# Four graph layers on one core: the contexts of the message phase as three passes of high and low parts, with a new order of all engines in that cycle

**Profiler page.** How to read it: one execution, slowest core, us unless ns; L and a number is a source line. 1 busy time by engine, 2 the same in 40 slices (tenths; PEclk the granted TensorE clock), 3 DMA queues, 4 the chain that set the end, 5 groups by cost and what they waited for, 6 DMA issues and landing times. The chain is left out here.

```text
span 3136.1 us, 80979 instructions
## 1 busy us (share of the span) xinstructions
PE 3042.7 (97%) x27200; PEld 2788.2 (89%) x27200; DVE 2426.7 (77%) x5046; ACT 1642.9 (52%) x5686; POOL 1067.9 (34%) x1097
## 2 busy tenths in 40 slices
PE   8999999998999999999999999999999979999998
PEld 7999999987999999999988999999999869999997
DVE  6888888885887888778876777777777757887876
ACT  5777777773333233323333333333333348888887
POOL 3333333322444443444343222222222224444433
PEclk9999999998999999999999999999999989999999
DMA  4111111102011101110112111111111111111110
GB/s 145 42 47 40 42 47 40 42 27 93 29 40 39 40 29 40 38 40 28 40 41 65 49 50 50 50 50 50 50 50 49 37 38 55 52 51 50 52 54 33
DMA packets 145230, 149.21 MB, mean 48 GB/s; under 512 B 9744, under 2 KB 142736, under 8 KB 145168
## 3 DMA queue, kind: packets, MB, share of 16 engines
q1 hardware_dynamic: 145168, 148.42, 15.1%
HBM read 98.05 MB, written 50.33 MB: 47 GB/s over the span
## 5 line engine op out<-in xcount | busy, mean ns | idle before, releaser
L850 ACT ACTIVATE l_probs<-l_s,l_s_shift 128x128 f32<-128x128 f32 x1536 | 593.5, 398 | 3.9 <-DVE l_s_shift L1005 3.7
L857 ACT ACTIVATE l_probsT<-l_back 128x512 f32<-128x512 f32 x384 | 216.8, 599 | 173.5 <-PE l_back L692 173.4
L850 ACT ACTIVATION_READ_ACCUMULATOR l_probs<-l_s,l_s_shift 128x1 f32 x1536 | 303.6, 198 | 0.0
L111 PE MATMUL second_ring<-graph_weight_hi,second_hT_hi 128*128 128x384 f32 x768 | 282.5, 368 | 0.3 <-DVE second_hT_lo L1625 0.3
L111 PE MATMUL first_ring<-graph_weight_hi,first_hT_hi 128*128 128x384 f32 x768 | 267.2, 348 | 1.1 <-DVE first_hr L1680 0.8
L996 DVE TENSOR_TENSOR l_s<-l_SO,l_bias 128x1536 f32<-128x1536 f32 x128 | 225.0, 1757 | 53.5 <-PE l_SO L683 41.2
L113 PE MATMUL first_ring<-graph_weight_hi,first_hT_lo 128*128 128x384 f32 x768 | 258.5, 337 | 0.0
L113 PE MATMUL second_ring<-graph_weight_hi,second_hT_lo 128*128 128x384 f32 x768 | 258.2, 336 | 0.0
L112 PE MATMUL first_ring<-graph_weight_lo,first_hT_hi 128*128 128x384 f32 x768 | 258.0, 336 | 0.0
L112 PE MATMUL second_ring<-graph_weight_lo,second_hT_hi 128*128 128x384 f32 x768 | 257.8, 336 | 0.0
L1822 POOL TENSOR_SCALAR second_t<-second_t 128x768 f32<-128x768 f32 x63 | 174.8, 2774 | 236.9 <-DVE second_t L1772 236.9
(11 more groups left out here) (222 smaller groups left out, 9474.5 us busy)
## 6 DMA issues: line engine op xcount, KB each, us to landing
x_mid<-x SPq DMA_DIRECT2D x96, 384.0 KB, 2.5
x<-x_mid SPq DMA_DIRECT2D x96, 384.0 KB, 3.2
x<-in_x SPq DMA_DIRECT2D x32, 384.0 KB, 3.2
out<-x SPq DMA_DIRECT2D x32, 384.0 KB, 2.5
l_adj<-in_adj SPq DMA_DIRECT2D x64, 128.0 KB, 2.9
first_adj<-in_adj SPq DMA_DIRECT2D x64, 128.0 KB, 2.4
second_adj<-in_adj SPq DMA_DIRECT2D x64, 128.0 KB, 2.1
first_adjT<-in_adjT SPq DMA_DIRECT2D x32, 128.0 KB, 2.5
```

What stands on the lines that cost most here:

```text
L111: nc.tensor.matmul(out, lh, rh, start=c == 0, stop=False)
L850: ins = nc.scalar.activation(probs[:, g, r, c, :], s[:, g, r, c, :], ACT.Exp, bias=s_shift[:, g, r, c:c + 1], accum_out=s_sum[:, g, c, r:r ...
L857: nc.scalar.activation(probsT[:, g, c].rearrange("p r k -> p (r k)"), back[slot][:, :], ACT.Copy).then_inc(back_free[slot].sem, 1)
```

**Timings so far.**

| | before |
|---|---|
| median of 3 runs | 3136.93 us (3136.27 to 3138.19) |
| the profiled execution | 3137.97 us, its span 3136.1 us |
| granted TensorE clock, mean | 0.989 |
| PE busy | 3042.7 us (97%), 27200 instructions |
| PEld busy | 2788.2 us (89%) |
| DVE busy | 2426.7 us (77%), 5046 instructions |
| ACT busy | 1642.9 us (52%), 5686 instructions |
| POOL busy | 1067.9 us (34%), 1097 instructions |

**Computes.**

```python
h = jnp.maximum(_layernorm(x, axis=-1), 0.0)
x = x + _L2_gnn_ref(h, adj, ...)

def _L2_gnn_ref(hidden_state, adjacency_matrix, W_left, W_right, W_lin, b_lin, ln_a, ln_b):
    temper = float(np.sqrt(H))                       # H = 384
    adj_tri = jnp.triu(adj, k=1)
    diag_mask = jnp.triu(adj, k=0) - adj_tri
    for l in range(L):                               # L = 2
        m_left = jnp.einsum('bsh,oh->bso', h, W_left[l])
        m_right = jnp.einsum('bsh,oh->bso', h, W_right[l])
        u_left = jnp.einsum('bih,bjh->bij', h, m_left) / temper
        u_right = jnp.einsum('bih,bjh->bij', h, m_right) / temper
        u = u_left * adj_tri + u_left * diag_mask + u_right * jnp.swapaxes(adj_tri, 1, 2)
        delta_exp_u = jnp.exp(u) * adj
        attention = delta_exp_u / (jnp.sum(delta_exp_u, axis=2, keepdims=True) + 1e-10)
        h_lin = jnp.einsum('bsh,oh->bso', h, W_lin[l]) + b_lin[l]
        ctx = jnp.matmul(attention, h_lin)
        h = jax.nn.relu(_layer_norm(ctx, ln_a[l], ln_b[l]))
    return h
```

**Modification.** A context is now three fp32r matmuls: high weights with high linear, high with low, low with high, each of 386 columns. ScalarE makes the high parts of `delta` and `lin` by a copy, VectorE the low part of `delta`, GpSimd the low part of `lin`. The order of `cycle_2` changes on all four engines, as do the start and the end of the phase to match.

```diff
-        self.lin = sb("lin", [P, G, D + 1])
+        self.lin_f = sb("lin", [P, G, D])
+        self.lin = Split(sb("lin_hi", [P, G, D + 2], F32R), sb("lin_lo", [P, G, D + 2], F32R))
+        self.E = Split(sb("delta_hi", [P, G, P], F32R), sb("delta_lo", [P, G, P], F32R))
...
-            pe.wait_ge(self.E_ready.sem, at(self.E_ready, k, 1))
-        n = 6 + g
-        pe.wait_ge(self.free[n % 2].sem, at(self.free[n % 2], k, n // 2 + 1))
+            pe.wait_ge(self.E_lo_ready.sem, at(self.E_lo_ready, k, 1))
+        pe.wait_ge(self.lin_lo_ready.sem, at(self.lin_lo_ready, k, g + 1))
         pe.wait_ge(self.ctx_free.sem, at(self.ctx_free, k, g))
-        nc.tensor.matmul(self.ctx[:, 0:D + 1], self.E[:, g, :], self.lin[:, g, :], start=True, stop=True
-                         ).then_inc(self.ctx_full.sem, 1)
+        product(nc, self.ctx[:, 0:D + 2], [(self.E_split.hi[:, g, :], self.E_split.lo[:, g, :])],
+                [(self.lin.hi[:, g, :], self.lin.lo[:, g, :])]).then_inc(self.ctx_full.sem, 1)
...
+    def act_high_lin(self, act, k, g):
+        n = 6 + g
+        act.wait_ge(self.free[n % 2].sem, at(self.free[n % 2], k, n // 2 + 1))
+        self.nc.scalar.activation(self.lin.hi[:, g, 0:D], self.lin_f[:, g, :], ACT.Copy).then_inc(self.lin_hi_ready.sem, 1)
+    def act_high_delta(self, act, k):
+        act.wait_ge(self.E_ready.sem, at(self.E_ready, k, 1))
+        self.nc.scalar.activation(self.E_split.hi[:, :, :], self.E[:, :, :], ACT.Copy).then_inc(self.E_hi_ready.sem, 1)
...
+    def dve_low_delta(self, dve, k):
+        dve.wait_ge(self.E_hi_ready.sem, at(self.E_hi_ready, k, 1))
+        self.nc.vector.tensor_tensor(self.E_split.lo[:, :, :], self.E[:, :, :], self.E_split.hi[:, :, :].bitcast(F32),
+                                     ALU.subtract).then_inc(self.E_lo_ready.sem, 1)
...
-        nc.vector.tensor_tensor(self.lin[:, g, 0:D], self.ring[n % 2][:, 0:D], self.biases[0], ALU.add
+        nc.vector.tensor_tensor(self.lin_f[:, g, :], self.ring[n % 2][:, 0:D], self.biases[0], ALU.add
...
+    def pool_low_lin(self, pool, k, g):
+        pool.wait_ge(self.lin_hi_ready.sem, at(self.lin_hi_ready, k, g + 1))
+        self.nc.gpsimd.tensor_tensor(self.lin.lo[:, g, 0:D], self.lin_f[:, g, :], self.lin.hi[:, g, 0:D].bitcast(F32),
+                                     ALU.subtract).then_inc(self.lin_lo_ready.sem, 1)
...
             def cycle_2(k, more):
-                A2.pe_messages(pe, k + 1, 0, 1)
                 B2.pe_transpose_h(pe, k)
                 A2.pe_messages(pe, k + 1, 1, 0)
                 A2.pe_messages(pe, k + 1, 1, 1)
...
                 B2.pe_messages(pe, k, 0, 0)
                 B2.pe_messages(pe, k, 0, 1)
                 A2.pe_scores(pe, k + 1)
+                A2.pe_linear(pe, k + 1, A2.weights[2], 1, 7)
                 B2.pe_messages(pe, k, 1, 0)
                 B2.pe_messages(pe, k, 1, 1)
-                A2.pe_linear(pe, k + 1, A2.weights[2], 1, 7)
                 A2.pe_context(pe, k + 1, 0)
-                B2.pe_scores(pe, k)
+                B2.pe_linear(pe, k, B2.weights[2], 0, 6)
                 A2.pe_context(pe, k + 1, 1)
                 if more:
                     A2.pe_transpose_h(pe, k + 2)
-                B2.pe_linear(pe, k, B2.weights[2], 0, 6)
+                B2.pe_scores(pe, k)
                 B2.pe_linear(pe, k, B2.weights[2], 1, 7)
+                if more:
+                    A2.pe_messages(pe, k + 2, 0, 0)
                 B2.pe_context(pe, k, 0)
                 if more:
-                    A2.pe_messages(pe, k + 2, 0, 0)
+                    A2.pe_messages(pe, k + 2, 0, 1)
                 B2.pe_context(pe, k, 1)
...
             def cycle_2(k, more, late):
-                A2.act_messages(act, k + 1, 0, 1)
                 B2.act_h(act, k)
                 A2.act_messages(act, k + 1, 1, 0)
                 if late:
                     B2.act_rstd(act, k - 1)
                 A2.act_messages(act, k + 1, 1, 1)
-                B2.act_messages(act, k, 0, 0)
-                B2.act_messages(act, k, 0, 1)
                 if more:
                     norm2.act_rstd(act, k + 2)
+                B2.act_messages(act, k, 0, 0)
+                A2.act_high_lin(act, k + 1, 0)
+                B2.act_messages(act, k, 0, 1)
                 A2.act_exp_u(act, k + 1)
+                A2.act_high_delta(act, k + 1)
+                A2.act_high_lin(act, k + 1, 1)
                 B2.act_messages(act, k, 1, 0)
                 B2.act_messages(act, k, 1, 1)
-                B2.act_exp_u(act, k)
+                B2.act_high_lin(act, k, 0)
                 if more:
                     A2.act_h(act, k + 2)
                 A2.act_rstd(act, k + 1)
+                B2.act_exp_u(act, k)
+                B2.act_high_delta(act, k)
+                B2.act_high_lin(act, k, 1)
                 if more:
                     A2.act_messages(act, k + 2, 0, 0)
+                    A2.act_messages(act, k + 2, 0, 1)
...
                     norm2.dve_moments(dve, k + 2, parity)
                 B.dve_normalise(dve, before)
                 A2.dve_lin(dve, k + 1, 0)
+                if more:
+                    norm2.dve_xhat(dve, k + 2)
                 A2.dve_weighted(dve, k + 1, 1 - parity)
                 A2.dve_delta_t(dve, k + 1, 1 - parity)
-                if more:
-                    norm2.dve_xhat(dve, k + 2)
                 A2.dve_lin(dve, k + 1, 1)
+                A2.dve_low_delta(dve, k + 1)
                 A2.dve_context(dve, k + 1, 0)
-                B2.dve_weighted(dve, k, parity)
+                B2.dve_lin(dve, k, 0)
                 A2.dve_context(dve, k + 1, 1)
-                B2.dve_delta_t(dve, k, parity)
-                B2.dve_lin(dve, k, 0)
                 if more:
                     A2.dve_low_h(dve, k + 2)
+                B2.dve_weighted(dve, k, parity)
                 B2.dve_lin(dve, k, 1)
+                B2.dve_delta_t(dve, k, parity)
+                B2.dve_low_delta(dve, k)
+                A2.dve_normalise(dve, k + 1)
                 B2.dve_context(dve, k, 0)
-                A2.dve_normalise(dve, k + 1)
                 B2.dve_context(dve, k, 1)
             def clear(S):
-                nc.vector.memset(S.lin[:, :, D:D + 1], 1.0)
+                nc.vector.memset(S.lin.hi[:, :, D:D + 1].bitcast(F32), 1.0)
+                nc.vector.memset(S.lin.hi[:, :, D + 1:D + 2].bitcast(F32), 0.0)
+                nc.vector.memset(S.lin.lo[:, :, D:D + 2].bitcast(F32), 0.0)
...
             def cycle_2(k, parity, more, late):
                 if more:
                     A2.pool_w(pool, k + 2, parity)
-                B2.pool_w(pool, k + 1, 1 - parity)
+                A2.pool_low_lin(pool, k + 1, 0)
                 if late:
                     B2.final(pool, nc.gpsimd, k - 1)
+                A2.pool_low_lin(pool, k + 1, 1)
+                B2.pool_w(pool, k + 1, 1 - parity)
+                B2.pool_low_lin(pool, k, 0)
+                B2.pool_low_lin(pool, k, 1)
...
```

More of the change, by code:

```diff
@@ L1322, in __init__, with sb @@
     def __init__(self, core, ctx, tag):
-        def sb(name, shape):
-            return ctx.enter_context(core.nc.sbuf_tensor(f"{tag}_{name}", shape, F32))
+        def sb(name, shape, dt=F32):
+            return ctx.enter_context(core.nc.sbuf_tensor(f"{tag}_{name}", shape, dt))
         self.adjT = sb("adjT", [P, 2, G, P])
         self.mT = sb("mT", [P, C, G, 2, P])
-        self.lin = sb("lin", [P, G, D + 1])
+        self.lin_f = sb("lin", [P, G, D])
+        self.lin = Split(sb("lin_hi", [P, G, D + 2], F32R), sb("lin_lo", [P, G, D + 2], F32R))
+        self.E = Split(sb("delta_hi", [P, G, P], F32R), sb("delta_lo", [P, G, P], F32R))
         self.w = sb("w", [P, 2, G, 2, P])
@@ L1354, in __init__ @@
             self.adjT, self.mT, self.lin, self.w, self.uw = own.adjT, own.mT, own.lin, own.w, own.uw
-            self.u, self.std = own.u, own.std
+            self.u, self.std, self.lin_f, self.E_split = own.u, own.std, own.lin_f, own.E
         self.full = [sig(f"ring_full{j}", 4) for j in range(2)]
@@ L1372, in __init__ @@
         else:
+            self.E_hi_ready = sig("delta_hi_ready", 1)
+            self.E_lo_ready = sig("delta_lo_ready", 1)
+            self.lin_hi_ready = sig("lin_hi_ready", G)
+            self.lin_lo_ready = sig("lin_lo_ready", G)
             self.w_ready = sig("w_ready", 2)
@@ L2002, in _ @@
             A2.pe_messages(pe, 1, 0, 0)
+            A2.pe_messages(pe, 1, 0, 1)
             splits2.wait_all_split(pe)
@@ L2086, in _ @@
             B1.act_self(act, NP - 1, 0)
+            A2.act_high_lin(act, 0, 0)
             A2.act_exp_u(act, 0)
             B1.act_self(act, NP - 1, 1)
-            splits2.act_high(act, 3, 5)
+            A2.act_high_delta(act, 0)
+            splits2.act_high(act, 3, 4)
+            A2.act_high_lin(act, 0, 1)
+            splits2.act_high(act, 4, 5)
             A2.act_h(act, 1)
@@ L2094, in _ @@
             A2.act_messages(act, 1, 0, 0)
+            A2.act_messages(act, 1, 0, 1)
```

(11 more changed lines are left out.)

**After the run.**

| | before | after |
|---|---|---|
| median of 4 runs | 3137.45 us (3136.27 to 3138.19) | 3183.71 us (3179.03 to 3185.87) |
| the profiled execution, its span | 3137.97 us, 3136.1 us | 3185.87 us, 3184.1 us |
| granted TensorE clock, mean | 0.989 | 0.987 |

What follows compares the result with a forecast made beforehand. TensorE was taken to bound the message phase. 128 contexts at 0.19 us give back 24 us, 31 cycles losing 0.2 to 0.3 us cost 7 us: net 17 us, so 3120 us, range 3109 to 3136.

Steps and rivals of the forecast that it cites:

- counter-case: Message phase: slow add still meets GpSimd's work, both stages' split chains 0.5 us late, 1.0 against 0.76 us gained; near 3145 us.
- What bounds the kernel: Message phase: TensorE sets the time, VectorE has about a quarter free; a shorter TensorE stream shortens it unless a wait opens.
- The gain of a context: TensorE's contexts: 0.73 us as one full-precision product, about 0.54 us as three passes; 0.19 us back each, 24 us for 128.
- That just closes: Behind the first stage's scores: split chain of about 4.7 us fits under TensorE's linear and half the messages, about 4.75 us.
- 0.2 us forecast in front of the next linear: ScalarE takes the other stage's message copies behind the new copies, so the next linear may wait about 0.2 us.
- The slow operation on VectorE: Chain behind the scores: an add of 1.87 us, which in the case for a slower kernel still meets GpSimd's work.

**Why the prediction was wrong.**

The forecast was 3120 us (3109 to 3136), 17 us faster; the kernel took 3183.71 us, 46 us slower, beyond the 3145 us of its strongest counter-case.

**What bounds the kernel: right.** The forecast took TensorE to set the time in the message phase, so that a wait on it goes straight into the time. The middle cycle, 26.93 us before, is now 27.95 us, and 27 such cycles make 27.6 of the 48.0 us between the spans. In a stretch of 157 us in which TensorE was busy throughout before, it now idles 4.73 us.

**The gain of a context: mis-sized.** The forecast took 0.73 us for a plain fp32 context, from its start to the start of the scores behind it, and 0.54 us for three passes, so 0.19 us each and 24 us in all. But such a distance depends on what stands behind the context. In the same cycle before, another context stands ahead of messages:

```profile
2211.49 0.81 PE L1551 MATMUL second_ctx<-second_lin,second_delta 128*128 128x385 f32 x2
2211.84 0.58 PE L111 MATMUL first_ring<-first_hT_hi,graph_weight_hi 128*128 128x256 f32 x1
2212.25 0.28 PE L112 MATMUL first_ring<-first_hT_lo,graph_weight_hi 128*128 128x256 f32 x1
```

From its start to the second messages matmul lie 0.76 us, of which the first one is 0.12 us: the context took 0.64 us. With the new order and plain contexts it also took 0.64 us in front of the transposes, where three passes took 0.54 us. So the gain is 0.10 to 0.12 us, times 128 contexts 13 to 15 us. The shortest middle cycle of any kernel here with three passes, 26.44 us, says the same: 0.49 us under before, with four contexts in it. The Trainium skill, page "FP8 and Floating Point Precision", section "TensorE Precision Notes", says that true FP32 makes four passes through the array. The trace fits this: 0.64 us is 3.6 times the 0.177 us from one pass of 386 columns to the next.

**"That just closes": this is the step that failed.** The forecast compared the lengthened chain behind the scores with TensorE's work behind them for the first stage alone, about 4.7 against 4.75 us, and took 0.2 to 0.3 us per cycle as lost. The first stage did nearly close: its contexts cost 0.10 us of waiting per middle cycle in the mean. The 0.2 us forecast in front of the next linear did not show. The second stage was never counted in the sum. There the new order puts one linear and 18 messages matmuls, 3.8 us, while the chain to the low part of delta takes 4.1 us and its semaphore: 0.53 us of waiting. Then TensorE has nine matmuls until the second context, which needs the same bank, and VectorE reads that bank only after a normalisation: 0.55 us more, 0.68 us in the mean over 20 cycles. Each wait adds 0.1 us at the first pass behind it. In all TensorE loses 1.5 us per cycle, against the 0.49 us gained. The counter-case had named a part of this, the chains of both stages late by 0.5 us each, against 0.76 us gained; that was so for the second stage, but the wait for the bank was in no case.

**The main cause is this pair of waits at the second stage's contexts, made by the splits and the new order together.** With the second context in a bank of its own the middle cycle fell from 27.95 to 27.07 us and the kernel to 3156.05 us. With the low part of delta left out it fell to 26.96 us and the kernel to 3151.0 us, as VectorE then also reads the bank earlier. The savings do not add up, since the waits hang on one another. The order alone explains less than a third of it: with plain contexts and no splits it had a cycle of 27.23 us and took 3147.45 us, with 0.29 us of waiting for the bank. The splits alone, put into the order before, did not gain either: that kernel had a cycle of 29.06 us and took 3205.29 us, with 1.9 us of waiting for the low part of the linear.

**The start of the phase was in no term.** GpSimd finishes the last two pairs of the side phase later, and three cycles take 95.1 us instead of 81.4 us. With only these two finishes back in place they took 82.8 us and the kernel 3172.7 us. It takes the splits as well: with the new order, plain contexts and no splits the three cycles took 83.5 us, and GpSimd, without the low parts of the linear in its order, came to the last pair at 1684.86 us instead of 1706.88 us. Two mechanisms make it up. GpSimd's subtractions for the weights, 8.68 us, lay over a normalisation of VectorE, which took 5.18 us instead of 1.06 us; and x was stored and fetched late, a wait of 5.32 us. The granted clock was 0.84 over the first of these cycles, 0.94 in the same cycle before and 1.00 there with the finishes back, so part of the 13.7 us is TensorE at its lower level. How much, no run separates.

**The slow operation on VectorE: right in kind.** The counter-case had the slow add meet GpSimd's work. In one middle cycle of the changed kernel the add took only 0.42 us, but the new subtraction for delta took 2.05 us instead of 0.42 us, as long as GpSimd's addition to x lasted. The Trainium skill, page "SBUF — State Buffer", section "SBUF: two separate sides", describes a port pair that VectorE and GpSimd take as an exclusive lock for a whole instruction. The trace agrees: the 2.05 us ended 0.29 us behind GpSimd's addition, and the 5.18 us at the start, two operations of 2.5 and 2.8 us, ended 0.21 us behind GpSimd's last subtraction of 2.9 us. Of the 27 middle cycles ten have the slow subtraction, and nine of these are the only ones in which the first stage's first context waits, 0.14 to 0.25 us. They last 28.23 us in the mean, the others 27.82 us.

**What stays open.** The end of the phase is 6.0 us longer. There the last contexts stand alone and every step of the longer chain shows, with up to 3.11 us of waiting for the bank, where it was 1.34 us before. It comes with the splits, since the new order without them lost nothing there (661.3 us against 661.9 us); with the second context in its own bank it was still 666.0 us, and which of the splits costs it stays open. With three edits together (the second context in its own bank, no low part of delta, the two finishes of the side phase early) the kernel took 3130.22 us, ratio 0.9983 (0.9973 to 0.9992), with a cycle of 26.62 us. So there is a gain of the kind that was forecast, but of 0.31 us per cycle instead of 0.76 us, and that kernel leaves the low part of delta out. Whether the waits can be removed with the low part kept was not run.

**What to carry to other kernels.**

When a change lengthens a chain behind a full engine, compare chain and cover for every stage of the cycle, not for the first one met, and then follow each buffer that the delayed work frees late. Price an instruction in front of more than one neighbour, and its replacement in front of the same one, as the distance between two starts depends on both. An order made for the steady cycle also moves the work where two phases meet: look there for an engine whose late duty holds a load or another engine.

**What the runs showed of the hardware that was not expected.**

- After a wait of TensorE the first fp32r pass of 386 columns is followed by the next after 0.28 us, where 0.177 us is usual between running passes. Behind the scores, where TensorE did not wait, the first pass of a linear (384 columns) takes the same 0.28 us, instead of 0.174 us.
- VectorE's subtraction of 256 elements took 2.05 us beside a GpSimd addition of 1.84 us and 0.42 us without it; two normalisations took 5.18 us beside three GpSimd subtractions of 8.68 us in all, and 1.01 us when these ended first.
- TensorE's clock fell in the wake of gaps of 2.81 and 3.24 us at the start of the phase and of 1.75 us two cycles later (granted 0.50 in 5 us), but not behind the regular gaps of 0.4 us in the middle, where it was 1.00. Nor does every long gap lower it: with the finishes of the side phase early, TensorE idled 3.35 us at the start of the phase and the granted clock stayed at 1.00.
